# Softmax reciprocals spread over partitions through a small table in memory, in the attention stage of a macaron block

## The chip, the core and the metric

The kernel runs on one core of a Trainium2 chip. The core has TensorE (PE, matrix multiplies into PSUM), VectorE (DVE), ScalarE (ACT), GpSimd (POOL), and SyncE (SP), which here issues nearly all DMAs. The engines run side by side, each through its own list of instructions in order, and meet only at semaphores. The metric is the device time of one execution in microseconds (us).

## The reference, cut to what matters

```python
x = x + 0.5 * ffn(layernorm(x))      # 8 experts, top-1 routing, 4096 tokens of 128
x = x + attention(layernorm(x))      # below
x = x + 0.5 * ffn(layernorm(x))

def attention(x, Wq, Wk, Wv, Wo):    # B=16, T=256, D=128, H=16 heads of 64
    q, k, v = x @ Wq, x @ Wk, x @ Wv             # then split into heads
    q, k = rope(q), rope(k)
    attn = softmax(q @ k.T / 8)                  # 256 x 256 for each head and batch
    return (attn @ v) @ Wo
```

Everything is float32. The division by the softmax's sum is the part that this change moves.

## The kernel before, in words

Three stages follow one another: the first expert layer, the attention, the second expert layer. The attention runs from about 174 us to about 922 us of the span. Its unit is a **slot** (b, g): one of 16 batches and one of 8 pairs of heads, 128 slots in all. A slot's work is spread over several slots in time. In slot g, the engines do in this order (a number in brackets says which pair is worked on):

- PE (`pe_slot`): scores(g) (L809); the four transposes of E(g-1) for head 0 (L818); in slots 2, 3, 6 and 7 a projection of V (L798); the wait for V's eviction; the transposes of E(g-1) for head 1; the projection of Q and K of pair g+3 (L792); the output projection (L844) of pair g-4; `pe_turn_recip`, two transposes (L826), and `pe_pv` (L836), P times V, both of pair g-2. Slot 4 has some transposes more (L851, L784).
- ACT (`act_slot`): copy of P times V (g-3) out of PSUM (`act_ot`, L944), eviction of the transposed E (L949), of V (L936), and the exponentials (L956).
- DVE (`dve_slot`): the reciprocals of the softmax's sums of pair g-1 (`dve_recip`, L1049, 128x4 numbers); the row maxima of scores(g) (L1042); `dve_ot` (g-3), the product of P times V by the reciprocals; `dve_rope` (g+3), which writes qk and rot_w (L1035, L1036).
- POOL: `pool_spread` (g-1), which copies 128x4 reciprocals to 128x256; `pool_rot` (g+3), which adds the swapped rotary half to qk (L1138).
- SP (`attention_sync`): nothing but `sp_swap`, in order of pairs: when rope of a pair is done, four DMAs of 64 KB each move rot_w's blocks of 32 partitions to their neighbours' places in w_raw (L1173).

Queries lie on partitions where the sums are made, but on the free axis in P times V. So the reciprocals have to be turned: POOL widens them to 64 equal columns for each head, PE transposes that into the second half of PV_BANK, and DVE multiplies. `pe_turn_recip` also holds the wait by which PE may write PV_BANK again.

P_BANK receives both V's projection and the next Q and K projection. So PE waits for ACT to evict V before `pe_project_qk`.

Every batch after the first runs in hardware loops on PE, ACT and DVE; SP's and POOL's lists are written out.

Of the kernel before, what the change touches and what calls it, by code (L numbers as in the profile page):

```python
# [18 lines left out]
F32 = mybir.dt.float32  # L19
# [7 lines left out]
P = 128  # L27
# [58 lines left out]
def macaron_kernel(nc, x, wq, wk, wv, wo, wr, br, w1, b1, w2, b2, consts, out):  # L86
# [3 lines left out]

    WIDTH = (D, D + 1)
    grouped_x = [nc.dram_tensor(f"grouped_x{k}", [NGP * P, WIDTH[k]], F32).ap() for k in range(PARTS)]
    results = nc.dram_tensor("results", [(PT + NGP) * P, D], F32).ap()
    grouped_y = [nc.dram_tensor(f"grouped_y{k}", [NGP * P, D], F32).ap() for k in range(PARTS)]

    with ExitStack() as ctx:
# [154 lines left out]
        max_set = sem("max_set")  # L251
        exp_set = sem("exp_set")
        recip_set = sem("recip_set")
        spread_set = sem("spread_set")
        ot_out = sem("ot_out")
        et_mm = sem("et_mm")
        et_set = sem("et_set")
        pv_mm = sem("pv_mm")
# [560 lines left out]
                                      E[:, g % 2, x, t, kt * P:(kt + 1) * P], ident)  # L819
            mm.then_inc(et_mm, 1)  # L820

        def pe_turn_recip(pe, b, g):
            pe.wait_ge(spread_set, NP * b + g + 1)
            wait(pe, ot_set, NP * b + g)
            for t in range(QT):
                pe.transpose(bank[PV_BANK][:, SEQ + t * P:SEQ + (t + 1) * P], spread[g % 2][:, t * P:(t + 1) * P], ident)  # L826

        def pe_pv(pe, b, g):
            half, j = g // PAIRS, g % PAIRS
            pe.wait_ge(et_set, HEADS * b + 2 * g + 2)  # L830
            if j == 0:
                pe.wait_ge(v_set, 4 * b + 2 * half + 2)
            for kt in range(QT):
                for x in range(2):
                    i = 2 * j + x
                    mm = pe.matmul(bank[PV_BANK][HEAD * x:HEAD * x + HEAD, 0:SEQ], V[:, half, kt, i * HEAD:(i + 1) * HEAD],  # L836
                                   ET[g % 2][:, x, kt * SEQ:(kt + 1) * SEQ], start=(kt == 0), stop=(kt == QT - 1))
            mm.then_inc(pv_mm, 1)
# [15 lines left out]
        def pe_slot(pe, b, g, first, last):  # L854
            G = NP * b + g
            pe_scores(pe, b, g)
            if g == LEAD + 2 and not last:
                pe.wait_ge(xT_lo_set, b + 2)
            if g == LEAD + 2 and not first:
                pe.wait_ge(wo_added, QT * b)  # L860
            if not (first and g < 1):
                pe_turn_e(pe, *shifted(b, g, -1), 0)
            v = v_slot(g)
            if v and not (last and v[0] == 0):
                pe.wait_ge(rope_w, G + LEAD) if ahead(b, g - 1, last) else None
                pe_project_v(pe, v[0], v[1], P_BANK)
            if v and ahead(b, g, last):
                pe.wait_ge(v_set, 4 * b + g + 1 if g < PAIRS else 4 * b + g - 1)
            elif ahead(b, g, last):
                pe.wait_ge(rope_w, G + LEAD)  # L870
            if not (first and g < 1) and v:
                pe_turn_e(pe, *shifted(b, g, -1), 1)
            if ahead(b, g, last):
                pe_project_qk(pe, *shifted(b, g, LEAD))
            if not (first and g < 1) and not v:
                pe_turn_e(pe, *shifted(b, g, -1), 1)
            if not (first and g < 4):
                pe_wo(pe, *shifted(b, g, -4))
            if g == LEAD + 1:
                pe.wait_ge(et_set, HEADS * b + 2 * g)  # L880
                if not first:
                    pe_turn_wo(pe, b - 1, T_BANK)
                if not last:
                    pe_turn_x(pe, b + 1)
            if not (first and g < 2):
                pe_turn_recip(pe, *shifted(b, g, -2))
                pe_pv(pe, *shifted(b, g, -2))

        def pe_batch(pe, b, first=False, last=False):
# [3 lines left out]
        def attention_tensor(pe):  # L893
            pe.wait_ge(w_lo_set, 1)
            pe_turn_x(pe, 0)
            pe.wait_ge(xT_lo_set, 1)
            pe_project_qk(pe, 0, 0)
            pe_project_v(pe, 0, 0, WO_BANK)
            pe.wait_ge(rope_w, 1)
            pe_project_qk(pe, 0, 1)  # L900
            pe.wait_ge(v_set, 1)
            pe_project_v(pe, 0, 1, WO_BANK)
            pe.wait_ge(rope_w, 2)
            pe_project_qk(pe, 0, 2)
            pe_batch(pe, 0, first=True)
            with pe.Fori(1, BATCH - 1) as b:
                pe_batch(pe, b)
            b = BATCH - 1
            pe_batch(pe, b, last=True)
            pe.wait_ge(exp_set, HEADS * BATCH - 2)  # L910
            turn_rows(pe, ffn[1], 0)
            turn_rows(pe, ffn[1], 1)
            pe_turn_e(pe, b, NP - 1, 0)
            pe_wo(pe, b, NP - 4)
            logits(pe, ffn[1], 0)
            pe_turn_e(pe, b, NP - 1, 1)
            pe_turn_recip(pe, b, NP - 2)
            pe_pv(pe, b, NP - 2)
            pe_wo(pe, b, NP - 3)
            turn_rows(pe, ffn[1], 2)  # L920
            logits(pe, ffn[1], 1)
            pe_turn_recip(pe, b, NP - 1)
            pe_pv(pe, b, NP - 1)
            turn_rows(pe, ffn[1], 3)
            logits(pe, ffn[1], 2)
            pe_wo(pe, b, NP - 2)
            logits(pe, ffn[1], 3)
            pe_wo(pe, b, NP - 1)
            rank(pe, ffn[1], 0)
            pe_turn_wo(pe, b, WO_BANK)  # L930
# [7 lines left out]
        def act_x_hi(act, b):  # L938
            act.wait_ge(xT_mm, b + 1)
            act.activation(xT_hi[:, :], bank[T_BANK][:, 0:SEQ], ACT.Copy).then_inc(xT_hi_set, 1)  # L940

        def act_ot(act, b, g):
            act.wait_ge(pv_mm, NP * b + g + 1)
            act.activation(OT[:, g, :], bank[PV_BANK][:, 0:SEQ], ACT.Copy).then_inc(ot_out, 1)  # L944

        def act_et(act, b, g, x):
            act.wait_ge(et_mm, HEADS * b + 2 * g + x + 1)
# [15 lines left out]
            act.activation(woT[:, :], bank[WO_BANK][:, 0:SEQ], ACT.Copy).then_inc(woT_set, 1)  # L963

        def act_slot(act, b, g, first, last):
            if not (first and g < 3):
                act_ot(act, *shifted(b, g, -3))
            if not (first and g < 1):
                act_et(act, *shifted(b, g, -1), 0)
            v = v_slot(g)  # L970
            if v and not (last and v[0] == 0):
                act_v(act, 4 * b + g if g < PAIRS else 4 * b + g - 2, v[0], v[1], P_BANK)
            act_exp(act, b, g, 0)
            if not (first and g < 1):
                act_et(act, *shifted(b, g, -1), 1)
            if g == LEAD + 1 and not last:
                act_x_hi(act, b + 1)
            act_exp(act, b, g, 1)
            if g == 3 and not first:
                act_wo(act, b - 1)  # L980
            if last and g == 5:
                act_sqrt(act, of_part(0), ffn[1].var_ready, 1, ffn[1].sqrt_ready)
# [5 lines left out]
        def attention_scalar(act):  # L988
# [9 lines left out]
                act_batch(act, b)  # L998
            b = BATCH - 1
            act_batch(act, b, last=True)  # L1000
            act_ot(act, b, NP - 3)
            turned_out(act, ffn[1], 0)
            act_et(act, b, NP - 1, 0)
            turned_out(act, ffn[1], 1)
            act_et(act, b, NP - 1, 1)
            act_ot(act, b, NP - 2)
            turned_out(act, ffn[1], 2)
            act_ot(act, b, NP - 1)
            turned_out(act, ffn[1], 3)
            act_wo(act, b)  # L1010

# [33 lines left out]
        def dve_recip(dve, b, g):  # L1045
            p = g % 2
            dve.wait_ge(exp_set, HEADS * b + 2 * g + 2)
            wait(dve, spread_set, NP * b + g - 1)
            dve.reciprocal(recip[:, p, :, :].rearrange("p t x -> p x t"), total[:, p, :, :]).then_inc(recip_set, 1)  # L1049

        def dve_ot(dve, b, g):
            dve.wait_ge(ot_out, NP * b + g + 1)
            dve.tensor_tensor(OT[:, g, :], bank[PV_BANK][:, SEQ:2 * SEQ], OT[:, g, :], ALU.mult).then_inc(ot_set, 1)

        def dve_wo(dve, b, at):
            dve.wait_ge(wo_turned, b + 1)
# [80 lines left out]
            pair = qk[:, half, j, :, :].rearrange("p k s -> p (k s)")  # L1137
            pool.tensor_tensor(pair, pair, w_raw[:, g % 2, :], ALU.add).then_inc(qk_set, 1)  # L1138

        def pool_spread(pool, b, g):  # L1140
            pool.wait_ge(recip_set, NP * b + g + 1)
            wait(pool, pv_mm, NP * b + g - 1)
            pool.tensor_copy(spread[g % 2].rearrange("p (t x d) -> p t x d", t=QT, x=2),
                             recip[:, g % 2, :, :].unsqueeze(3).to_broadcast([P, QT, 2, HEAD])).then_inc(spread_set, 1)

        def pool_batch(pool, b, first=False, last=False):
            for g in range(NP):
                if not (first and g < 1):
                    pool_spread(pool, *shifted(b, g, -1))
                if first:  # L1150
                    for k in range(2):
                        gather(pool, ffn[0], PT + 2 * g + k)
# [3 lines left out]
        def attention_gpsimd(pool):  # L1156
# [4 lines left out]
            pool_batch(pool, 0, first=True)  # L1161
            for b in range(1, BATCH):
                pool_batch(pool, b, last=b == BATCH - 1)
            pool_spread(pool, BATCH - 1, NP - 1)

        def sp_swap(sp, b, g):
            sp.wait_ge(rope_w, NP * b + g + 1)
            wait(sp, qk_set, NP * b + g - 1)  # L1170
            for n in range(4):
                here, there = 32 * n, 32 * (n ^ 1)
                sp.dma_start(w_raw[there:there + 32, g % 2, :], rot_w[here:here + 32, g % 2, :]  # L1173
                             ).then_inc(swapped[g % SWAPS], 16)

        def attention_sync(sp):
            sp.wait_ge(w_lo_set, 1)
            for b in range(BATCH):
                for g in range(NP):
                    sp_swap(sp, b, g)  # L1180


        def blank_rows(sp, k):
# [105 lines left out]
```

## Time and profile before

| | us |
|---|---|
| median of 3 runs | 1082.88 (1082.84 to 1083.86) |
| the profiled execution's own time | 1082.67 |
| its span in the profile | 1080.8 |
| PE busy | 916.3 (85%) |
| DVE busy | 665.3 (62%) |
| ACT busy | 580.9 (54%) |
| POOL busy | 351.3 (32%) |

The mean granted TensorE clock was 0.969 of full speed. Matmuls overlap in the array, so the length of a group of matmuls is read from the chain of work and not from the sum of their durations. Issuing a DMA keeps SP for a while and is listed as "SPq"; "to landing" runs from the start of that issue until the semaphore that tells of the data's arrival. SP doesn't count as busy, so its load has to be put together from the issues.

### The profile page before, as it was taken

The page shows a single profiled execution, that of the slowest core. Times are in us where ns is not written, and L with a number is a line of the kernel's source. Part 1 is how long each engine was busy: PE and PEld are TensorE (multiplying, and loading weights), DVE is VectorE, ACT ScalarE, POOL GpSimd, SP SyncE. Part 2 cuts the span into 40 slices and gives each one's busy share as a digit, 9 for nine tenths or more (in the row PEclk, how much of TensorE's full clock was granted, in tenths as well). Part 3 has the DMA queues.
Part 4 walks back from the last instruction along what each step waited for, and adds up shares of the span by engine and source line. Part 5 has one row for each costly group of instructions (what it writes and reads, how often), then busy time and mean ns, then how long its engine had stood idle before and what let it go on. Part 6 is the DMA issues. An engine that isn't in the chain of part 4 may idle for free.

```text
span 1080.8 us, 24172 instructions
## 1 busy us (share of the span) xinstructions
PE 916.3 (85%) x6353; PEld 690.8 (64%) x6354; DVE 665.3 (62%) x1920; ACT 580.9 (54%) x1735; POOL 351.3 (32%) x398
## 2 busy tenths in 40 slices
PE   3469997988999887899899998899988998479983
PEld 3459995656666665666666666666666665469873
DVE  6557796646665656555555555555555564667775
ACT  1223342666666665666666666666666666223321
POOL 0572321742222222223222222222222221550472
PEclk9999998999999998999999999999999999579997
DMA  9832321322111121122211211212112120132224
GB/s 240 264 92 64 81 73 48 83 53 50 46 47 48 44 49 34 44 49 49 49 47 41 52 47 47 49 41 52 47 44 49 44 55 1 35 93 63 68 74 137
DMA packets 77546, 70.04 MB, mean 65 GB/s; under 512 B 16928, under 2 KB 55872, under 8 KB 77504
## 3 DMA queue, kind: packets, MB, share of 16 engines
q1 hardware_dynamic: 73152, 60.65, 22.6%
q0 software_dynamic: 4352, 8.94, 2.8%
q8 instruction: 13, 0.21, 0.1%
q14 instruction: 29, 0.24, 0.1%
HBM read 20.21 MB, written 15.77 MB: 33 GB/s over the span
## 4 chain that ended last, share of the span: by engine, by line
PE 70%; issue 7%; ACT 7%; POOL 6%; DVE 6%; DMA 3%; SPq 1%; DVEq 0%; ACTq 0%; POOLq 0%
PE bank L818 13%; PE bank L809 12%; PE bank L836 11%; PE bank L792 6%; PE bank L367 6%; PE bank L346 5%; PE bank L844 4%; PE bank L798 4%; ACT V L936 3%; PE bank L356 3%; PE bank L826 3%; POOL XN L746 2%; ACT E L956 2%; POOL grouped_x L717 2%; POOL results L734 1%
## 5 line engine op out<-in xcount | busy, mean ns | idle before, releaser
L1138 POOL TENSOR_TENSOR qk<-qk,w_raw 128x512 f32<-128x512 f32 x128 | 163.4, 1276 | 524.2 <-DMA w_raw<-rot_w 524.0
L956 ACT ACTIVATE E<-bank,negmax 128x256 f32<-128x256 f32 x512 | 237.0, 473 | 10.3 <-DVE negmax L1042 10.3
L1042 DVE TENSOR_REDUCE negmax<-bank 128x2 f32<-128x512 f32 x256 | 164.9, 686 | 123.5 <-PE bank L809 123.2
L818 PE MATMUL bank<-con,E 128*128 128x128 f32 x1024 | 166.3, 285 | 64.1 <-ACT V L936 53.1
L818 PEld LDWEIGHTS bank<-con,E 128*128 128x128 f32 x1024 | 108.8, 142 | 143.9 <-issue 137.2
L1035 DVE TENSOR_TENSOR qk<-bank,con 128x512 f32<-128x512 f32 x128 | 87.9, 687 | 123.3 <-PE bank L792 121.5
L809 PE MATMUL bank<-qk 64*128 64x256 f32 x1024 | 148.2, 409 | 2.6 <-POOL qk L1138 2.6
L633 DVE TENSOR_SCALAR shared<-bank,b_col 128x128 f32<-128x128 f32 x384 | 108.1, 344 | 37.5 <-PE bank L356 32.2
L459 ACT ACTIVATE shared<-bank 128x512 f32<-128x512 f32 x96 | 57.3, 597 | 133.5 <-PE bank L346 132.1
L809 PEld LDWEIGHTS bank<-qk 64*128 64x128 f32 x1024 | 89.7, 189 | 58.1 <-issue 44.3
L949 ACT ACTIVATE ET<-bank 128x512 f32<-128x512 f32 x128 | 76.6, 599 | 85.9 <-PE bank L818 85.9
L949 ACT ACTIVATE w_raw<-bank 128x512 f32<-128x512 f32 x128 | 76.5, 598 | 76.8 <-PE bank L818 76.6
L367 PE MATMUL bank<-W,shared 128*128 x768 | 102.8, 277 | 6.9 <-DVE shared L633 6.4
L956 ACT ACTIVATION_READ_ACCUMULATOR E<-bank,negmax 128x1 f32 x512 | 105.8, 207 | 0.0
L367 PEld LDWEIGHTS bank<-W,shared 128*128 128x128 f32 x768 | 93.3, 192 | 9.9 <-issue 9.8
L717 POOL DMA_INDIRECT grouped_x<-XN,place x64 | 64.6, 1010 | 76.4 <-DVE place L593 57.8
L1036 DVE TENSOR_TENSOR rot_w<-bank,con 128x512 f32<-128x512 f32 x128 | 87.2, 681 | 0.0
L792 PE MATMUL bank<-xT_hi,w_hi 128*128 128x256 f32 x256 | 83.6, 327 | 1.7 <-DVE xT_lo L1026 0.9
L944 ACT ACTIVATE shared<-bank 128x256 f32<-128x256 f32 x128 | 49.1, 384 | 59.1 <-PE bank L836 59.1
L844 PE MATMUL bank<-shared,Wo 128*128 128x256 f32 x256 | 76.5, 381 | 0.0
L746 POOL DMA_INDIRECT XN<-grouped_y,place x48 | 46.2, 962 | 88.3 <-DMA grouped_y<-Y 75.5
L792 PE MATMUL bank<-xT_lo,w_hi 128*128 128x256 f32 x256 | 72.4, 283 | 0.0
(120 smaller groups left out, 1560.0 us busy)
## 6 DMA issues: line engine op xcount, KB each, us to landing
w_raw<-rot_w SPq DMA_DIRECT2D x512, 64.0 KB, 2.0
grouped_y<-Y SPq DMA_DIRECT2D x72, 64.0 KB, 1.6
XG<-grouped_x SPq DMA_DIRECT2D x48, 64.5 KB, 1.9
XG<-grouped_x SPq DMA_DIRECT2D x48, 64.0 KB, 1.9
X<-in_x SPq DMA_DIRECT2D x4, 512.0 KB, 7.2
out<-X SPq DMA_DIRECT2D x8, 256.0 KB, 4.1
grouped_x<-blank SPq DMA_DIRECT2D x1, 1548.0 KB, 20.1
grouped_x<-blank SPq DMA_DIRECT2D x1, 1536.0 KB, 9.0
```

The lines of the kernel that those rows point to most:

```text
L367: mm = pe.matmul(bank[5 + p][:, 0:D], HT[:, p, c, :], W2[:, bass.ds(e2 * (FC * D) + c * D, D)], start=(c == 0), stop=(c == FC - 1))
L633: ins = dve.tensor_scalar(HT[:, p, c, :], bank[3 + p][:, c * P:(c + 1) * P], b1_col[:, bass.ds(e * FC + c, 1)], 0.0, ALU.add, ALU.max)
L792: mm = pe.matmul(bank[P_BANK][:, kind * SEQ:(kind + 1) * SEQ], ws[:, 2 * kind + half, cols], xs[:, :], start=(a == 0), stop=(a == 2))
L809: mm = pe.matmul(bank[2 * p + x][:, t * SEQ:(t + 1) * SEQ], qk[rows, half, j, 0, t * P:(t + 1) * P], qk[rows, half, j, 1, :], start=True, ...
L818: mm = pe.transpose(bank[T_BANK][:, kt * SEQ + t * P:kt * SEQ + (t + 1) * P], E[:, g % 2, x, t, kt * P:(kt + 1) * P], ident)
L836: mm = pe.matmul(bank[PV_BANK][HEAD * x:HEAD * x + HEAD, 0:SEQ], V[:, half, kt, i * HEAD:(i + 1) * HEAD], ET[g % 2][:, x, kt * SEQ:(kt + 1 ...
L844: mm = pe.matmul(bank[WO_BANK][:, 0:SEQ], Wo[:, g, :], OT[:, g, :], start=(g == 0), stop=(g == NP - 1))
L949: act.activation(ET[g % 2][:, x, :], bank[T_BANK][:, :], ACT.Copy).then_inc(et_set, 1)
L956: ins = act.activation(E[:, p, x, t, :], bank[2 * p + x][:, t * SEQ:(t + 1) * SEQ], ACT.Exp, bias=negmax[:, p, x, t:t + 1], accum_out=tota ...
L1035: dve.tensor_tensor(qk[:, half, j, :, :].rearrange("p k s -> p (k s)"), bank[P_BANK][:, :], cos_t, ALU.mult)
L1042: dve.tensor_reduce(negmax[:, p, x, :], bank[2 * p + x][:, :].rearrange("p (t s) -> p t s", t=QT), AX.X, ALU.max, negate=True).then_inc(ma ...
L1138: pool.tensor_tensor(pair, pair, w_raw[:, g % 2, :], ALU.add).then_inc(qk_set, 1)
```

## The change

- A small table in memory, `recip_rows`, 4 rows of 128 numbers, in two copies.
- SP gets a new step, `sp_spread` (b, g). It waits for `recip_set`, issues one DMA that writes the 128x4 reciprocals into the table with the two axes exchanged (512 numbers of 4 bytes), waits until that DMA has landed, and issues two DMAs that read the table's rows back into `spread`, each to 64 partitions (two runs of 512 bytes for each partition). It also waits for `ot_set`, since `spread` has two copies.
- In SP's list, slot g now holds `sp_spread` (g-1) and then `sp_swap` (g+3); the first three swaps stand ahead. Before it held only `sp_swap` (g).
- `pool_spread`, `pe_turn_recip` and `act_ot` are gone. `dve_ot` now reads P times V straight from PSUM and `spread` from SBUF, and waits for `pv_mm` and `spread_in`. The wait for `ot_set` moves to `pe_pv`.
- `dve_recip` waits for the table's write of two pairs before.
- In the slots that project V, the second group of transposes of E moves ahead of the wait for V's eviction.

```diff
+    recip_rows = [nc.dram_tensor(f"recip_rows{k}", [2 * QT, P], F32).ap() for k in range(2)]
...
-        def pe_turn_recip(pe, b, g):
-            pe.wait_ge(spread_set, NP * b + g + 1)
-            wait(pe, ot_set, NP * b + g)
-            for t in range(QT):
-                pe.transpose(bank[PV_BANK][:, SEQ + t * P:SEQ + (t + 1) * P], spread[g % 2][:, t * P:(t + 1) * P], ident)
-
         def pe_pv(pe, b, g):
             half, j = g // PAIRS, g % PAIRS
             pe.wait_ge(et_set, HEADS * b + 2 * g + 2)
+            wait(pe, ot_set, NP * b + g)
...
                 pe_project_v(pe, v[0], v[1], P_BANK)
+            if not (first and g < 1) and v:
+                pe_turn_e(pe, *shifted(b, g, -1), 1)
             if v and ahead(b, g, last):
                 pe.wait_ge(v_set, 4 * b + g + 1 if g < PAIRS else 4 * b + g - 1)
             elif ahead(b, g, last):
                 pe.wait_ge(rope_w, G + LEAD)
-            if not (first and g < 1) and v:
-                pe_turn_e(pe, *shifted(b, g, -1), 1)
...
-                pe_turn_recip(pe, *shifted(b, g, -2))
                 pe_pv(pe, *shifted(b, g, -2))
...
-        def act_ot(act, b, g):
-            act.wait_ge(pv_mm, NP * b + g + 1)
-            act.activation(OT[:, g, :], bank[PV_BANK][:, 0:SEQ], ACT.Copy).then_inc(ot_out, 1)
...
         def dve_recip(dve, b, g):
             p = g % 2
             dve.wait_ge(exp_set, HEADS * b + 2 * g + 2)
-            wait(dve, spread_set, NP * b + g - 1)
+            if not (isinstance(b, int) and NP * b + g < 2):
+                ob, og = shifted(b, g, -2)
+                dve.wait_ge(recip_out[og % SWAPS], 16 * (NP // SWAPS * ob + og // SWAPS + 1))
...
         def dve_ot(dve, b, g):
-            dve.wait_ge(ot_out, NP * b + g + 1)
-            dve.tensor_tensor(OT[:, g, :], bank[PV_BANK][:, SEQ:2 * SEQ], OT[:, g, :], ALU.mult).then_inc(ot_set, 1)
+            dve.wait_ge(pv_mm, NP * b + g + 1)
+            dve.wait_ge(spread_in[g % SWAPS], 32 * (NP // SWAPS * b + g // SWAPS + 1))
+            dve.tensor_tensor(OT[:, g, :], bank[PV_BANK][:, 0:SEQ], spread[g % 2], ALU.mult).then_inc(ot_set, 1)
...
-        def pool_spread(pool, b, g):
-            pool.wait_ge(recip_set, NP * b + g + 1)
-            wait(pool, pv_mm, NP * b + g - 1)
-            pool.tensor_copy(spread[g % 2].rearrange("p (t x d) -> p t x d", t=QT, x=2),
-                             recip[:, g % 2, :, :].unsqueeze(3).to_broadcast([P, QT, 2, HEAD])).then_inc(spread_set, 1)
...
+        def sp_spread(sp, b, g):
+            done = NP // SWAPS * b + g // SWAPS
+            sp.wait_ge(recip_set, NP * b + g + 1)
+            wait(sp, spread_in[(g - 2) % SWAPS], 32 * (NP // SWAPS * shifted(b, g, -2)[0] + shifted(b, g, -2)[1] // SWAPS + 1))
+            sp.dma_start(recip_rows[g % 2].rearrange("n q -> q n"), recip[:, g % 2, :, :].rearrange("q t x -> q (t x)"),
+                         allow_slow_non_contiguous=True).then_inc(recip_out[g % SWAPS], 16)
+            sp.wait_ge(recip_out[g % SWAPS], 16 * (done + 1))
+            wait(sp, ot_set, NP * b + g - 1)
+            for x in range(2):
+                sp.dma_start(spread[g % 2][HEAD * x:HEAD * x + HEAD, :].rearrange("p (t q) -> p t q", t=QT),
+                             recip_rows[g % 2][x::2, :].unsqueeze(0).to_broadcast([HEAD, QT, P])).then_inc(spread_in[g % SWAPS], 16)
+
         def attention_sync(sp):
             sp.wait_ge(w_lo_set, 1)
+            for g in range(LEAD):
+                sp_swap(sp, 0, g)
             for b in range(BATCH):
                 for g in range(NP):
-                    sp_swap(sp, b, g)
+                    if b or g:
+                        sp_spread(sp, *shifted(b, g, -1))
+                    if b < BATCH - 1 or g + LEAD < NP:
+                        sp_swap(sp, *shifted(b, g, LEAD))
+            sp_spread(sp, BATCH - 1, NP - 1)
```

## Rows read from the trace of the kernel before

**Rows 1.** The page: busy time, and lines of the chain that ended last.

```profile
PE 916.3 (85%) x6353; PEld 690.8 (64%) x6354; DVE 665.3 (62%) x1920; ACT 580.9 (54%) x1735; POOL 351.3 (32%) x398
...
PE bank L818 13%; PE bank L809 12%; PE bank L836 11%; PE bank L792 6%; PE bank L367 6%; PE bank L346 5%; PE bank L844 4%; PE bank L798 4%; ACT V L936 3%; PE bank L356 3%; PE bank L826 3%; POOL XN L746 2%; ACT E L956 2%; POOL grouped_x L717 2%; POOL results L734 1%
```

**Rows 2.** The chain in order of time, one V slot: start, length, what.

```profile
500.24 0.61 ACT V L936
500.85 0.23 issue
501.08 0.63 PE bank L818 x4
...
502.84 0.22 PE bank L826 x2
```

**Rows 3.** Waits: of PE, and of SP: total, times, longest.

```profile
PE bank L818 <- ACT V L936: 53.1, 62, 0.9
...
SPq L1173 <- DVE rot_w L1036: 390.5, 125, 6.9
```

**Rows 4.** Timeline of SP, POOL and PE: one swap until the scores.

```profile
508.03 0.51 SPq L1173 DMA_DIRECT2D w_raw<-rot_w  x1
...
509.85 0.59 SPq L1173 DMA_DIRECT2D w_raw<-rot_w  x1
...
511.90 1.27 POOL L1138 TENSOR_TENSOR qk<-qk,w_raw 128x512 f32<-128x512 f32 x1 [2.56 <-DMA w_raw<-rot_w]
...
513.54 1.13 PE L809 MATMUL bank<-qk 64*128 64x256 f32 x8
```

**Rows 5.** Timeline of PE: slot 4 of two batches, eight apart.

```profile
529.80 0.44 PE L851 MATMUL bank<-con,woT 128*128 128x128 f32 x2 [0.25 <-ACT w_raw L949]
...
887.88 0.44 PE L851 MATMUL bank<-con,woT 128*128 128x128 f32 x2 [0.25 <-ACT w_raw L949]
```

**Rows 6.** DMA issues: count, KB each, us from issue to landing.

```profile
w_raw<-rot_w SPq DMA_DIRECT2D x512, 64.0 KB, 2.0
grouped_y<-Y SPq DMA_DIRECT2D x72, 64.0 KB, 1.6
...
XG<-grouped_x SPq DMA_DIRECT2D x48, 64.0 KB, 1.9
...
grouped_x<-con SPq DMA_DIRECT2D x1, 12.0 KB, 6.1
```

**Rows 7.** SP's issues of three lines: duration in ns, minimum, median, maximum.

```profile
L279 SPq DMA_DIRECT2D XG<-grouped_x x96: 327/337/452, 60.3 to 1050.1; - x96
...
L1198 SPq DMA_DIRECT2D br_all<-in_br x1: 433/433/433, 8.8 to 8.8; - x1
...
L1215 SPq DMA_DIRECT2D grouped_x<-con x1: 584/584/584, 890.5 to 890.5; - x1
```

**Rows 8.** DMA packets from 892 to 893 us, during L1215's transfer.

```profile
DMA packets 1702, 0.01 MB, mean 7 GB/s; under 512 B 1702, under 2 KB 1702, under 8 KB 1702
```

**Rows 9.** Timeline: first batch, and the end of the attention stage.

```profile
186.62 0.68 DVE L1036 TENSOR_TENSOR rot_w<-bank,con 128x512 f32<-128x512 f32 x1
...
229.40 0.18 DVE L1049 RECIPROCAL recip<-total 128x4 f32<-128x4 f32 x1 [4.28 <-DMA XN<-grouped_y,place]
...
902.26 2.08 PE L809 MATMUL bank<-qk 64*128 64x256 f32 x8
...
908.37 0.18 DVE L1049 RECIPROCAL recip<-total 128x4 f32<-128x4 f32 x1 [2.36 <-ACT E L956]
...
921.54 0.38 PE L851 MATMUL bank<-con,woT 128*128 128x128 f32 x2
...
926.26 1.03 POOL L717 DMA_INDIRECT grouped_x<-XN,place  x1 [17.25 <-DVE place L593]
```

**Rows 10.** Windows: window, length, busy time by engine, then the clock.

```profile
898.00:901.00 3.00, 0.20 (x2) 0.20 (x2) 3.00 (x11) 1.24 (x5) 0.40 (x1) 1.00 0.00 0
...
902.00:903.00 1.00, 1.00 (x8) 0.66 (x6) 0.79 (x4) 0.57 (x3) 0.15 (x1) 0.50 0.00 0
```

More of the change, by code:

```diff
@@ L253, in macaron_kernel @@
         recip_set = sem("recip_set")
-        spread_set = sem("spread_set")
-        ot_out = sem("ot_out")
+        recip_out = [sem(f"recip_out{n}") for n in range(4)]
+        spread_in = [sem(f"spread_in{n}") for n in range(4)]
         et_mm = sem("et_mm")
@@ L916, in attention_tensor @@
             pe_turn_e(pe, b, NP - 1, 1)
-            pe_turn_recip(pe, b, NP - 2)
             pe_pv(pe, b, NP - 2)
@@ L921, in attention_tensor @@
             logits(pe, ffn[1], 1)
-            pe_turn_recip(pe, b, NP - 1)
             pe_pv(pe, b, NP - 1)
@@ L965, in act_slot @@
         def act_slot(act, b, g, first, last):
-            if not (first and g < 3):
-                act_ot(act, *shifted(b, g, -3))
             if not (first and g < 1):
@@ L1000, in attention_scalar @@
             act_batch(act, b, last=True)
-            act_ot(act, b, NP - 3)
             turned_out(act, ffn[1], 0)
@@ L1005, in attention_scalar @@
             act_et(act, b, NP - 1, 1)
-            act_ot(act, b, NP - 2)
             turned_out(act, ffn[1], 2)
-            act_ot(act, b, NP - 1)
             turned_out(act, ffn[1], 3)
@@ L1138, in pool_rot @@
             pool.tensor_tensor(pair, pair, w_raw[:, g % 2, :], ALU.add).then_inc(qk_set, 1)
-        def pool_spread(pool, b, g):
-            pool.wait_ge(recip_set, NP * b + g + 1)
-            wait(pool, pv_mm, NP * b + g - 1)
-            pool.tensor_copy(spread[g % 2].rearrange("p (t x d) -> p t x d", t=QT, x=2),
-                             recip[:, g % 2, :, :].unsqueeze(3).to_broadcast([P, QT, 2, HEAD])).then_inc(spread_set, 1)
         def pool_batch(pool, b, first=False, last=False):
             for g in range(NP):
-                if not (first and g < 1):
-                    pool_spread(pool, *shifted(b, g, -1))
                 if first:
@@ L1163, in attention_gpsimd @@
                 pool_batch(pool, b, last=b == BATCH - 1)
-            pool_spread(pool, BATCH - 1, NP - 1)
         def sp_swap(sp, b, g):
```

## The prediction, made before the changed kernel ran

> **What bounds the kernel now.** I read the page first. PE is busy for 85% of the span, no other engine for more than 64%, and the chain that ended last is mostly PE lines [rows 1]. The chain in order of time, in the middle of the attention, then says what a slot is made of: PE work end to end, with one wait. In a slot that projects V, PE stands for V's eviction (0.61 us) and for 0.23 us of issue behind it, 0.84 us [rows 2]; the waits list has this 62 times, 53.1 us in all [rows 3]. A batch of eight slots takes (887.88 - 529.80) / 8 = 44.76 us [rows 5], 5.6 us a slot.
>
> The third view is SP's queue, as the new work goes there. SP now waits 390.5 us for rope to finish [rows 3], so it has room. One swap is four issues, from 508.03 to 509.85 + 0.59 = 510.44, 2.41 us of SP's time [rows 4]. They are not free: SP's time counts by issues, and not by bytes.
>
> **What is taken off PE.** The two transposes of the reciprocals hold the chain for 0.22 us [rows 2], not the two durations that the page's sums would suggest. 128 x 0.22 = 28 us. In a V slot the four transposes of E, 0.63 us [rows 2], now run during the eviction of V, so of 0.84 us some 0.2 stay: 62 x 0.63 = 39 us. Together 67 us, or for a batch 8 x 0.22 + 4 x 0.63 = 4.28 us: 44.76 would become 40.5, or 5.06 a slot. ACT loses a copy and POOL a copy in each slot. Neither bounds a slot, so I count nothing. DVE's product stays one instruction of the same 256 columns with one operand in PSUM: nothing. The wait for `ot_set` moves past two short transposes and is met by the same DVE instruction: nothing. All these hold only while PE is the bound.
>
> **What is put on SP.** SP's list is in order, and `sp_spread` contains a round trip: the write to the table must land before the reads are issued, and behind the reads stand the next swap's four issues, whatever the state of rope. While it waits for the landing, SP can do nothing else. So one slot costs SP, however early its inputs are there:
>
> - The write, issue to landing: W.
> - Waking and the two reads: 0.05 + 2 x (0.43 + 0.05) = 1.0 us. The nearest row is a read from memory broadcast over partitions, 433 ns; plain reads of 128 rows take 337 ns [rows 7], the swaps up to 590 ns [rows 4]. That bounds the two reads by 0.8 and 1.3 us. Their landing is not waited for by SP.
> - The swap: 2.41 and one gap of 0.04 to what follows, 2.45 us [rows 4], plus 0.05 for its waits.
>
> That is W + 3.5 us. The trace has no write of 512 scattered numbers, but it has one of the same kind: 12 KB, 3072 numbers of 4 bytes to memory, 6.1 us to landing [rows 6], with 1702 packets in one microsecond at its height [rows 8]: a packet for each number. The Trainium skill, page "DMA: Bandwidth & Descriptors", section "Rules for kernel authors", says that a strided last dimension becomes one descriptor per element; the trace agrees, 1702 packets carrying about 0.01 MB.
>
> From below, a dense 64 KB store lands in 1.6 us [rows 6]. Between the two rows, per number: (6.1 - 1.6) / 3072 x 512 = 0.75, W = 2.35 us. From above: at 1702 packets per us the 3072 were gone 1.8 us after they started, and the rest of the 6.1 us is start and tail; if none of that shrinks with the count, W = 6.1 - 1.8 + 0.3 = 4.6 us. I take W = 2.5: the tail of the large one looks like writes queued at the memory, which go with the count, and I add a little because here all 512 land within 2 KB, close together. SP's time for a slot is then **6.0 us** (4.9 to 8.4 with all bounds at one end), against PE's 5.06. SP becomes the bound, and PE's gain of 67 us vanishes into waiting.
>
> Can the queue run ahead to hide it? No. Swap and rope run three slots ahead, and that lead is used up once; then each PE slot waits for `qk`, which POOL makes after the swap has landed. What is late next is scores(g+3), then everything behind it. DVE's `dve_ot` and `dve_rope` also wait for SP, but for steps which are over by then, since the loop over two steps (landing, rope, swap: 2.0 + 1.4 + 2.45) is shorter than two of 6.0.
>
> **The sum.** SP's first full step starts when rope of pair 3 is done and swapped: 186.62 + 0.68 + 2.45 = 189.8 [rows 9]. 124 steps of 6.0 follow until the last swap is issued: 933.8. From the last issue's end to the scores it takes 513.54 - 510.44 = 3.1 us [rows 4]: 936.9. From the last scores to the stage's last transposes PE took 921.54 - 902.26 = 19.3 us [rows 9], less two pairs of removed transposes, 18.8. I add 2 us for a wait that doesn't hide: in the first batch POOL's last gathers stand behind a `pool_rot` that is later now, and DVE stands for them already (4.28 us) [rows 9]. The stage ends at 957.7 and not at 921.5, 36.2 us later. Against the profiled execution's own time, 1082.7 + 36.2 = **1119 us**; the median of the runs shown is 0.2 above that execution, which changes nothing.
>
> The break-even is a step of 5.71 us, (921.5 - 189.8 - 3.1 - 18.8 - 2) / 124, or W = 2.2 us. Each 0.1 us on the step is 12.4 us of time. Two moved things are hidden: the last `sp_spread` runs after the last reciprocals, about 3.5 us behind 908.37, well ahead of PE's last P times V; and the 12 KB write, formerly issued at 890.5 and now behind that spread (908.4 + 3.5 + 6.1 = 918.0), is wanted by POOL only at 926.26 [rows 9], all of them later by the same shift.
>
> **Rivals.**
> - *A small write pays only a fixed share.* If W is 2.0 as for a swap [rows 6], the step is 5.5 us, still SP's bound but under the break-even: 124 x 0.2 = 25 us less than before, 1058 us. For it speaks that 512 packets need only 0.3 us at the rate of [rows 8]. Against it stand the 6.1 us. The same page of the Trainium skill, section "Anatomy of one DMA", gives a fixed 2.0 us plus bytes over 436 GB/s, made for the GpSimd path; by an estimate from it this write of 2 KB would take 2.0 us, and the sum would be this rival's. The trace doesn't agree for scattered numbers: 12 KB took 6.1.
> - *SP is hidden and PE stays the bound.* 1082.7 - 67 = 1016 us. It needs a step under 5.06, so W under 1.6, below the fastest row [rows 6], and would mean that I misjudge what holds SP.
> - *The tail of scattered writes doesn't shrink, or writes that lie close hinder each other.* At W = 4.6 the step is 8.1 us and the stage ends 189.8 + 1004.4 + 3.1 + 18.8 + 2 = 1218: 1379 us. Beyond W = 3.1 I count it as this case.
> - *The clock.* After 3 us of hardly any PE work the granted clock went from 1.00 to 0.50 [rows 10]. PE would stand a good half microsecond to 1.5 us a slot, about as long as the present stands of 0.84, with which the mean clock of the execution is 0.969; I give it nothing of its own, and it would add to the case above.
>
> **How the numbers follow.** My forecast, a step of 5.72 to 6.6 us: 0.57, its own range 1085 to 1193. The small write at its fixed share: 0.15. PE the bound: 0.08. The long write: 0.20, of which about 0.11 lies above a step of 7.0, 1243 us. The point is the likeliest, 1119. The range goes from 1048 to 1243. What a measurement of this kernel can tell from no change is 0.2%, about 2 us. Faster 0.21 (the two first rivals, less what falls inside that band), same 0.03, slower 0.76.
>
> **What the changed profile would show.** SP's waits for `rot_w` (390.5 us) nearly gone, and in their place waits of SP on its own write, about 2 us x 127. A period of the L851 transposes of 48 us for a batch and not 44.8 or 40.5. PE idle, before L809, for POOL's qk, in most slots; PE's share of the span under 80%. The write's landing in the list of DMA issues is the disputed number, 2.5 us. The stand for V's eviction falls from 53 us to below 15 either way. What would make me wrong: a landing under 2.2 us; reads or swaps that issue faster when the queue is full; or SP still waiting for `recip` or rope in most slots, which would say that it isn't the bound.

## The result, and the profile after

The changed kernel takes 2045.61 us (median of 4 runs, 2044.43 to 2046.79) against 1082.86 us. The ratio is 1.889, 95% interval 1.886 to 1.892. I had forecast slower, 1119 us, with a range up to 1243: the sign and the place were right, the size was wrong by a factor of 27 (962.8 us more instead of 36).

The page of the changed kernel, with the lines that answer to [rows 1]: busy time, the clock in 40 slices, the chain that ended last, and DMA issues.

```profile
PE 1206.1 (59%) x6097; PEld 841.4 (41%) x6098; DVE 674.2 (33%) x1920; ACT 539.4 (26%) x1607; POOL 307.1 (15%) x270
...
PEclk9999667777777776777777777667777777665798
...
DMA 59%; SPq 22%; PE 9%; issue 4%; DVE 2%; POOL 2%; DVEq 0%; ACT 0%; POOLq 0%
...
w_raw<-rot_w SPq DMA_DIRECT2D x512, 64.0 KB, 2.4
XG<-recip_rows SPq DMA_DIRECT2D x256, 64.0 KB, 3.8
...
recip_rows<-recip SPq DMA_DIRECT2D x128, 2.0 KB, 8.8
```

The chain is no longer PE's: 81% of it are DMAs and SP's issues. The last line has the culprit: the smallest DMA of the attention, 2 KB, takes 8.8 us to land. The forecast had 2.5.

Next SP's waits, and all issues of the new write (L1158): durations in ns, first and last start, then landing.

```profile
SPq L1163 <- DMA recip_rows<-recip: 1103.5, 128, 11.1
...
SPq L1147 <- DVE rot_w L1020: 4.6, 1, 4.6
```

```profile
L1158 SPq DMA_DIRECT2D recip_rows<-recip x128: 361/528/2337, 190.0 to 1862.3; - x128
...
DMA to landing us min/median/max: 8.3/8.8/11.7
```

SP hardly waits for rope (390.5 us before, [rows 3]); it waits for its own write, 1103.5 us. From its first and last start comes SP's step: (1862.3 - 190.0) / 127 = 13.17 us. The chain in order of time of the changed kernel shows one such step without a gap:

```profile
801.59 9.01 DMA recip_rows<-recip
810.62 0.63 SPq L1163
...
811.30 0.61 SPq L1163
...
812.01 0.56 SPq L1151
...
814.58 8.60 DMA recip_rows<-recip
```

From 810.62 to 814.58 are 3.96 us for the two reads and the four issues of the swap. Forecast was 3.5. The rest is the write.

The DMA packets of that same write, in the windows 802 to 803 and 803 to 810 us:

```profile
DMA packets 557, 0.07 MB, mean 68 GB/s; under 512 B 525, under 2 KB 525, under 8 KB 557
...
DMA packets 19, 0.00 MB, mean 0 GB/s; under 512 B 19, under 2 KB 19, under 8 KB 19
```

Nearly all of the 512 packets have started by 803, at a rate like that of [rows 8]. Then there are 7 us with 19 small packets in all, and only at 810.6 is the write reported as landed. So the long time is neither issue nor queue nor packets; it is the completion. What the completion itself waits for, no view shows.

What waits for that on the other engines, the waits of PE, and the one of DVE behind the first of them:

```profile
PE bank L832 <- DVE shared L1040: 522.8, 105, 18.6
PE bank L832 <- issue: 81.2, 17, 6.4
...
PE bank L810 <- POOL qk L1125: 61.1, 53, 7.2
...
PE bank L793 <- ACT V L929: 3.6, 16, 0.3
```

```profile
DVE shared L1040 <- DMA XG<-recip_rows: 375.1, 123, 18.4
```

PE stands ahead of P times V (L832) for the product of the pair before, and the product waits for `spread` (XG in the rows). The stands for V are gone, 53.1 us before [rows 3] and 3.6 now, and nothing is gained by it. The clock's tenths are 6 and 7 in most slices, where the mean before was 0.969. PE idles about 5 us in a slot now: from 810.3 to 815.6 it had no matmul at all, and in the 4.4 us after that the granted clock was 0.50, the lower of its two levels (1.2 GHz). The scores of a pair took 2.08 us there and not 1.13 [rows 4]. That this costs little is read from the chain, in which PE has 9%; no run has the clock alone changed.

### The profile page after: what moved, and what is told of

Same layout as the page of the kernel before. It is cut to its first block, busy times and chain, and to the rows that moved or that the text cites. A ratio compares the mean times of both kernels' runs of the same rounds, so it can differ in the third digit from the quotient of the medians.

```text
span 2042.6 us, 23899 instructions
## 1 busy us (share of the span) xinstructions
PE 1206.1 (59%) x6097; PEld 841.4 (41%) x6098; DVE 674.2 (33%) x1920; ACT 539.4 (26%) x1607; POOL 307.1 (15%) x270
## 4 chain that ended last, share of the span: by engine, by line
DMA 59%; SPq 22%; PE 9%; issue 4%; DVE 2%; POOL 2%; DVEq 0%; ACT 0%; POOLq 0%
DMA recip_rows<-recip 57%; SPq L1151 14%; SPq L1163 8%; PE bank L368 3%; PE bank L347 3%; PE bank L357 2%; POOL grouped_x L718 1%; POOL results L735 1%; POOL XN L747 1%; PE bank L410 1%; DMA XG<-recip_rows 1%; PE bank L396 0%; PE bank L326 0%; DMA X<-in_x 0%; DVE XN L503 0%
## 5 line engine op out<-in xcount | busy, mean ns | idle before, releaser
L832 PE MATMUL bank<-w_raw,V 128*64 128x256 f32 x512 | 119.9, 615 | 329.7 <-DVE shared L1040 329.7
L810 PE MATMUL bank<-qk 64*128 64x256 f32 x1024 | 253.1, 642 | 61.1 <-POOL qk L1125 61.1
L832 PE MATMUL bank<-ET,V 128*64 128x256 f32 x512 | 122.7, 628 | 274.3 <-DVE shared L1040 193.1
L1035 DVE RECIPROCAL recip<-total 128x4 f32<-128x4 f32 x128 | 22.8, 178 | 735.6 <-DMA recip_rows<-recip 711.2
L819 PE MATMUL bank<-con,E 128*128 128x128 f32 x1024 | 216.4, 349 | 11.6 <-ACT w_raw L938 4.7
L810 PEld LDWEIGHTS bank<-qk 64*128 64x128 f32 x1024 | 146.9, 311 | 177.4 <-POOL qk L1125 129.6
L832 PEld LDWEIGHTS bank<-w_raw,V 128*64 128x64 f32 x512 | 51.0, 206 | 374.7 <-issue 293.0
L819 PEld LDWEIGHTS bank<-con,E 128*128 128x128 f32 x1024 | 149.2, 179 | 116.0 <-issue 114.5
L832 PEld LDWEIGHTS bank<-ET,V 128*64 128x64 f32 x512 | 51.3, 211 | 319.7 <-issue 220.9
L1040 DVE TENSOR_TENSOR shared<-bank,XG 128x256 f32<-128x256 f32 x128 | 54.3, 425 | 375.1 <-DMA XG<-recip_rows 375.1
L460 ACT ACTIVATE shared<-bank 128x512 f32<-128x512 f32 x96 | 57.3, 597 | 133.1 <-PE bank L347 128.7
```

Of the source, the lines that this page charges most:

```text
L810: mm = pe.matmul(bank[2 * p + x][:, t * SEQ:(t + 1) * SEQ], qk[rows, half, j, 0, t * P:(t + 1) * P], qk[rows, half, j, 1, :], start=True, ...
L819: mm = pe.transpose(bank[T_BANK][:, kt * SEQ + t * P:kt * SEQ + (t + 1) * P], E[:, g % 2, x, t, kt * P:(kt + 1) * P], ident)
```

## The experiments

Unless said otherwise, an experiment is the changed kernel with the edit shown. SP's step is worked out as above, (last start - first start) / 127 of the write's issues.

**1. The moved wait for V alone,** on the kernel before.

```diff
+            if not (first and g < 1) and v:
+                pe_turn_e(pe, *shifted(b, g, -1), 1)
             if v and ahead(b, g, last):
                 pe.wait_ge(v_set, 4 * b + g + 1 if g < PAIRS else 4 * b + g - 1)
...
-            if not (first and g < 1) and v:
-                pe_turn_e(pe, *shifted(b, g, -1), 1)
```

Expected: 

> The kernel before with one part of the change alone: in slots that project V, the second group of transposes of E stands ahead of the wait for V's eviction. The reciprocals go their old way. Theory (PE is the bound, the transposes of 0.63 us fill a stand of 0.84 us): 62 slots x 0.63 = 39 us less, 1044 us; the stands of L818 for V (53 us) give place to about 0.2 us each. Rival (ACT or DVE becomes the bound at once, since the order of evictions shifts): less than half of that, over 1063 us.

Measured: 1051.64 us against 1082.0, ratio 0.972 (0.970 to 0.973), 30.4 us less. The chain in order of time, a V slot:

```profile
499.92 0.70 PE bank L798 x3
500.62 0.08 issue
500.70 0.63 PE bank L818 x4
501.33 0.95 PE bank L792 x6
```

The projection of Q and K took 0.71 us where nothing held it (a slot without V, at 516.91), so 0.24 are left of the stand for V, and 0.08 stand ahead of the transposes. 0.84 have become 0.32: 62 x 0.52 = 32 us. This part of the change is good by itself.

**2. Without the write.** The table is filled once and only read; the wait of `dve_recip` for the write goes too.

```diff
+            for k in range(2):
+                sp.dma_start(recip_rows[k], ones[0:2 * QT, :]).then_inc(table_in, 16)
...
-            sp.dma_start(recip_rows[g % 2].rearrange("n q -> q n"), ...).then_inc(recip_out[g % SWAPS], 16)
-            sp.wait_ge(recip_out[g % SWAPS], 16 * (done + 1))
```

Expected: 

> The changed kernel without the table's write in each slot: the table is filled once, with ones, and only read back, so the division by the softmax's sum is left out of the result. Theory (the round trip through the write is all that costs): SP needs 13.17 - 9.23 = 3.9 us for a slot, PE is the bound again at about 5.1, and the whole gives PE's gain of 67 us: 1016 us. Rival (the two reads, their landing of 3.8 us, or the six DMAs of a slot on one queue already bind): a step over 5.6 us, 1080 us or more.

Measured: 1024.7 us, ratio 0.946 (0.944 to 0.948). SP's largest waits of this run:

```profile
SPq L768 <- DVE shared L1038: 93.8, 118, 7.0
SPq L1149 <- DVE rot_w L1021: 73.4, 63, 2.0
```

SP waits for DVE again, so it isn't the bound. Everything of the change but the write is worth 57.3 us. Less the 30.4 of experiment 1, 27 us are left, 0.21 us in each of 128 slots. I put them down to the two transposes, for which the forecast had 28; no run takes these out alone. The 1020.9 us between this run and the changed kernel hang on one DMA of 2 KB.

**3 and 5. The same 512 numbers, farther apart,** and the control. Both write to a table that nobody reads.

```diff
+    recip_pad = [nc.dram_tensor(f"recip_pad{k}", [2 * QT, P * 16], F32).ap() for k in range(2)]
...
+            sp.dma_start(recip_pad[g % 2].rearrange("n (q s) -> q n s", s=16)[:, :, 0], ...)      # experiment 3
...
+            sp.dma_start(recip_dense[g % 2].rearrange("n q -> q n"), ...)                         # experiment 5
```

Expected of 3: 

> The changed kernel, writing the same 512 numbers of 4 bytes, but each 64 bytes from the next, into a table 16 times as wide that nobody reads; the reads come from a table filled once with ones (the division is left out). Theory (writes that share a 64-byte line wait for one another at the memory): landing 2.4 to 3 us, a step of 6.4 to 7 us, 1200 to 1280 us. Rival (a long tail belongs to any DMA of 4-byte writes): landing stays 8 to 9 us, about 2045 us.

Expected of 5: 

> The changed kernel with its write as it is, 512 numbers of 4 bytes into 2 KB, but into a table that nobody reads; the reads come from another one, filled once with ones (the division is left out). It is the control of the run with one number for each 64 bytes. Theory (the writes hold up one another): landing 8.8 to 9.2 us as in the changed kernel, about 2045 us. Rival (it was the reading back of the same rows that the write collided with): landing 2.1 to 2.6 us, about 1156 us.

Measured: 1155.97 us with 64 bytes from number to number, 2028.55 us dense (one run each). The write's issues and landing, experiment 3:

```profile
L1160 SPq DMA_DIRECT2D recip_pad<-recip x128: 354/528/592, 190.6 to 982.4; - x128
...
DMA to landing us min/median/max: 1.9/2.1/3.3
```

and experiment 5:

```profile
L1160 SPq DMA_DIRECT2D recip_dense<-recip x128: 354/528/594, 189.6 to 1845.8; - x128
...
DMA to landing us min/median/max: 8.2/8.6/11.4
```

Same count, same packets, same issue time of 528 ns: 2.1 us against 8.6. The steps are 6.23 and 13.04 us. The two ran on different chips, but experiment 7 below, with 32 bytes from number to number, ran on the chip of experiment 5 and took 1158.26 us. This settles it: what takes the landing from 2.1 to 8.6 us is that the numbers lie close, and not their being 512, or of 4 bytes, or the table being read back. Experiment 3 is also the step that I had predicted, a landing near 2.5 us and a step near 6, and its time lies inside my range.

**4. The swap ahead of the landing.**

```diff
+        def sp_read(sp, b, g):
+            done = NP // SWAPS * b + g // SWAPS
             sp.wait_ge(recip_out[g % SWAPS], 16 * (done + 1))
...
                         sp_swap(sp, *shifted(b, g, LEAD))
+                    if b or g:
+                        sp_read(sp, *shifted(b, g, -1))
```

`sp_spread`, ahead of the swap, keeps only the wait for `recip_set` and the write.

Expected: 

> The changed kernel, computing all of it, with SP's list in another order: the write, then the swap's four issues, then the wait for the landing and the two reads. Theory (SP's list is in order and its step is the sum of its parts, of which the swap can lie under the landing): the step goes from 13.2 to 13.2 - 2.45 = 10.7 us, 124 x 2.45 = 304 us less, about 1741 us. Rival (the write's landing is long because something else is queued ahead of it, so it grows when swaps are issued behind it; or a chain of DVE and PE binds): over 1900 us.

Measured: 1826.01 us (one run), 220 us less than the changed kernel and not 304. Its DMA issues, and the starts of the write:

```profile
w_raw<-rot_w SPq DMA_DIRECT2D x512, 64.0 KB, 7.4
...
recip_rows<-recip SPq DMA_DIRECT2D x128, 2.0 KB, 9.5
```

```profile
L1157 SPq DMA_DIRECT2D recip_rows<-recip x128: 354/540/2701, 189.4 to 1642.7; - x128
```

The swap does lie under the landing now, so SP's list is what adds up. The step is 11.44 us, 1.73 less than 13.17 and not 2.45, because the write lands 0.7 us later (9.5): a part of the rival was right too, and the time lies between the 1741 and the 1900 us of the two. The swaps issued behind the write land after 7.4 us instead of 2.4. SP had issued all four within 3.1 us of the write's start, so their completion came about when the write's did, though SP itself doesn't wait for it. The Trainium skill, page "DMA: Bandwidth & Descriptors", section "Queues, rings and completion order", says that a semaphore's increment lands only after every earlier write of that DMA engine; by that rule the swaps must show this, and the run agrees.

**6 to 10. What "close" means.** As the control, with other sizes and distances.

```diff
+            sp.dma_start(recip_half[g % 2].rearrange("n q -> q n"), recip[:, g % 2, 0, :], ...)        # 6: half of them
+            sp.dma_start(recip_pad[g % 2].rearrange("n (q s) -> q n s", s=8)[:, :, 0], ...)            # 7; s=4: 9; s=2: 10
+            sp.dma_start(recip_q[g % 2], recip[:, g % 2, :, :].rearrange("q t x -> q (t x)"))          # 8: runs of 16 bytes
```

Expected of 6: 

> As the control, but only half of the reciprocals are written, 256 numbers into 1 KB, still 16 to each 64 bytes (the reads come from the table of ones; the division is left out). Theory A (all close writes go one after the other, 7 us for 512, 14 ns each): landing 1.7 + 3.5 = 5.2 us, a step of 9.2 us, about 1530 us. Theory B (each 64-byte line has its own queue, and the lines run side by side): 16 writes for a line as before, landing 8.8 us, about 2000 us.

Expected of 7: 

> As the run with one number for each 64 bytes, but one for each 32 bytes, two to a 64-byte line (the division is left out). If the unit in which writes hinder each other is 64 bytes or more, two meet in a line: one more turn of about 7 / 16 = 0.4 us, landing 2.5 to 2.8 us, 1190 to 1215 us. If it is 32 bytes or less: landing 2.1 to 2.3 us, about 1156 us. If closeness counts by the size of the whole table (now 16 KB and not 32): between these and the changed kernel's 8.8.

Expected of 8: 

> As the control, the same 2 KB but with the numbers of one partition side by side, so that 128 runs of 16 bytes are written and not 512 of 4 (nobody reads them; the division is left out). Theory (the count of writes to one line is what costs, four now and not 16): landing 1.5 + 7 / 4 = 3.3 us, a step of 7.2 us, about 1280 us. Rival (it is the 2 KB as such, or 64 bytes written by several DMA engines): landing stays over 6 us, over 1600 us.

Expected of 9: 

> As the run with one number for each 32 bytes (landing 2.2 us), but one for each 16 bytes (the division is left out). Theory A (writes hinder each other inside 32 bytes, each further one by about 7 / 7 = 1 us, the dense table having eight): two in 32 bytes, landing 3.1 us, about 1267 us. Theory B (inside 64 bytes, and only when many are in a line; four runs of 16 bytes in a line cost nothing): landing 2.2 to 2.4 us, about 1160 us.

Expected of 10: 

> The same with one number for each 8 bytes, four in 32 and eight in 64 (the division is left out). Theory A (linear in the writes that meet in 32 bytes): landing 5 us, about 1510 us. Theory B (a threshold in a line of 64): anything between 3 and 8.6 us, and then not on A's straight line through 3.1 us for pitch 16 and 8.6 us for the dense table.

| run | numbers, distance | landing, median us | SP's step | time |
|---|---|---|---|---|
| 3 | 512, 64 bytes | 2.1 | 6.23 | 1155.97 |
| 7 | 512, 32 bytes | 2.2 | 6.29 | 1158.26 |
| 9 | 512, 16 bytes | 2.8 | 6.80 | 1227.41 |
| 10 | 512, 8 bytes | 4.0 | 7.81 | 1356.13 |
| 5 | 512, 4 bytes | 8.6 | 13.04 | 2028.55 |
| 6 | 256, 4 bytes | 8.2 | 12.36 | 1940.78 |
| 8 | 128 runs of 16 bytes, 2 KB | 1.6 | 5.86 | 1105.71 |

Each time is that of one run.

The last two rows in the profile's own words, experiment 6:

```profile
L1160 SPq DMA_DIRECT2D recip_half<-recip x128: 354/528/592, 189.6 to 1759.7; - x128
...
DMA to landing us min/median/max: 7.5/8.2/10.7
```

and experiment 8:

```profile
L1160 SPq DMA_DIRECT2D recip_q<-recip x128: 314/526/1382, 189.5 to 933.2; - x128
...
DMA to landing us min/median/max: 1.6/1.6/3.5
```

Half the numbers at the same density save 0.4 us of 8.6, where one queue for all of them would have brought 5.2. So the writes don't go one after another through a single place; how crowded they lie decides. Over the landing of 2.1 us, the excess is 0.1, 0.7, 1.9 and 6.5 us for 2, 4, 8 and 16 numbers in 64 bytes. That isn't my straight line (3.1 us for experiment 9 was near, 5 us for experiment 10 was not), and a threshold that leaves experiment 9 at 2.2 to 2.4 us isn't there either (my other theory's "anything between 3 and 8.6 us" for experiment 10 fits its 4.0, but could hardly have missed): from 4 numbers on, each doubling takes the excess to about three times. The rows come from three chips (3; 5 to 8; 9 and 10), and an excess of 0.1 us is too small to be read across them.

Runs of 16 bytes that fill the 2 KB as fully landed in 1.6 us: experiment 8 missed my 3.3 us by half, on the good side. It has four writes in 64 bytes, as experiment 9 has (2.8 us), but 128 in all and not 512, so count and size of a piece changed together there. Which unit the memory holds up isn't shown by these runs, as every table is filled evenly. Experiment 7's 2.2 us lies where I had put a unit of 32 bytes or less, but an excess of 0.1 us can as well be the start of the same curve. Nor is it shown why close writes hinder one another.

**11, 13 and 14. The wait for V put back** into the changed kernel (the edit of experiment 1, reversed), and the changed kernel again as control.

Expected of 11: 

> The changed kernel with the second group of transposes of E back behind the wait for V's eviction; it computes all of it. Theory (SP binds, PE waits for POOL's qk and for the products in any case, so the moved wait is worth nothing in the changed kernel): within 10 us of 2045 us. Rival (PE's work is in series with SP's step somewhere in a slot): 62 x 0.63 = 39 us more, or twice that at the lower clock.

Expected of 13: 

> The kernel of the eleventh run once more, now beside the changed kernel itself. Theory (SP binds, and the 58 us between the eleventh run and the changed kernel are another execution's landing of the same write, 8.8 against 9.2 us on average): within 10 us of the changed kernel in this call, and the two landings within 0.1 us. Rival (the moved wait really costs here, through the order in which writes and PE's or ScalarE's work fall): 40 to 60 us faster than the changed kernel in this call, with a landing shorter by 0.4 us.

Expected of 14: 

> The changed kernel itself, as the control of the run beside it. If the landing of the dense write differs from one chip or execution to another, this comes out away from 2045 us and near the run with the wait put back; if not, 2044 to 2047 us.

Measured: 1987.81 us in run 11, 58 us less than the changed kernel and outside my 10 us. On one chip side by side: 2081.44 us with the wait put back and 2080.89 us for the changed kernel (ratios to before 1.922, 1.918 to 1.927, and 1.924, 1.917 to 1.931). So the moved wait is worth nothing there, as SP binds. What varies is the dense write itself: its median landing was 8.4 us in run 11, 8.8 in the first run of the changed kernel and 9.0 in runs 13 and 14, with steps of 12.73, 13.17, 13.44 and 13.50 us, while the kernel before stayed within 1079 to 1085 us throughout. Executions of one kernel taken together agree far better (2044.43 to 2046.79 us for the changed kernel at first, 2080.12 to 2088.84 later). Run 11 was on another chip than runs 13 and 14; whether the chip or the table's place in memory makes the difference isn't shown.

**12. Runs of 16 bytes, issued by ScalarE.** Everything is computed.

```diff
+        def act_write(act, b, g):                                   # at the head of each act_slot, for pair g-1
+            act.wait_ge(recip_set, NP * b + g + 1)
...
+            act.dma_start(recip_q[g % 2], recip[:, g % 2, :, :].rearrange("q t x -> q (t x)")).then_inc(recip_out[g % SWAPS], 16)
...
+            for x in range(2):                                      # SP, after the landing
+                sp.dma_start(spread[g % 2][HEAD * x:HEAD * x + HEAD, 0:2 * QT * P - 1],
+                             recip_q[g % 2].rearrange("(a q) n -> a (q n)", a=1)[:, x:x + 2 * QT * P - 1].to_broadcast([HEAD, 2 * QT * P - 1])
+                             ).then_inc(spread_in[g % SWAPS], 16)
...
+                              spread[g % 2].rearrange("p (q t x) -> p t q x", t=QT, x=2)[:, :, :, 0], ALU.mult).then_inc(ot_set, 1)
```

Expected: 

> A version of the change that computes all of it: the table holds one partition's four numbers side by side, so it is written in 128 runs of 16 bytes (landing 1.6 us when tried alone); ScalarE issues that write ahead of its eviction of E; SP only waits for the landing and reads back, now runs of 2044 bytes for each of 64 partitions, shifted by one number for the second head; VectorE picks every fourth number. Theory (SP's step is then 2.45 + 1.4 + 0.1 = 4 us without any round trip of its own, PE is the bound at about 5.1): as without the write at all, 1025 us, up to 1035 us for ScalarE's extra issue of 0.4 to 0.5 us. Rival (the strided product on VectorE, or the doubled bytes read, or ScalarE at its issue binds): over 1052 us, no better than the moved wait alone.

Measured: 1028.57 us, ratio 0.950 (0.948 to 0.953): faster than before, and than experiment 1. SP's waits, and two lines of the groups between 250 and 850 us:

```profile
SPq L768 <- DVE shared L1051: 114.2, 113, 7.2
...
SPq L1163 <- DVE rot_w L1031: 65.0, 61, 1.3
...
SPq L1171 <- DMA recip_q<-recip: 18.3, 24, 2.0
```

```profile
L1051 DVE TENSOR_TENSOR shared<-bank,spread_odd 128x256 f32<-128x256 f32 x58 | 35.4, 610 | 0.0
L1051 DVE TENSOR_TENSOR shared<-bank,XG 128x256 f32<-128x256 f32 x57 | 34.8, 611 | 0.0
```

SP has room again: it waits for DVE, and for the write's landing only 18.3 us in all. The layout alone wouldn't do this. In experiment 8, with the same runs of 16 bytes but with SP issuing the write and standing for its landing, the step was 5.86 us and the time 1105.71, slower than the kernel before. The product that picks every fourth number takes 610 ns instead of 425, hidden while PE binds. The doubled bytes read and ScalarE's issue of 0.33 us are hidden nearly as well: the time is 3.9 us above that of experiment 2.

## Why the prediction was wrong, by its own steps

- **What bounds before, and what comes off PE** (67 us): right in kind, a sixth too high. The moved wait gave 30 us (forecast 39, because 0.32 us of the stand stays and not 0.2), and 27 us are left for the transposes (forecast 28), together 57.3 us in experiment 2.
- **SP becomes the bound, as its step contains a round trip:** right. The step is the sum of the write's landing, two reads and the swap, back to back, and PE's gain vanished. I priced what stands beside the landing at 3.5 us; it is 3.96, as each read's issue took about 0.62 us and not 0.43. With 1.39 us up to the next issue, the two reads are outside the 1.3 that I had as their upper bound: the nearest rows had neither their shape nor their price.
- **W, the write's landing: this step failed.** I took 2.5 us, with 4.6 as the upper bound, from the only scattered write in the trace, 3072 numbers in 6.1 us [rows 6]. That write puts its numbers 516 bytes apart (one column of rows of 129 numbers), and the table puts 16 into 64 bytes. I had seen that "all 512 land within 2 KB, close together", and added only a little for it. The write landed after 8.8 us. Experiment 3, with the numbers 64 bytes apart, landed in 2.1 us: the scaling by count (2.35) was good for that case, while the bound held nothing for density, which is worth 6.5 us. With 124 steps behind it, each microsecond of W is 124.
- **Where PE stands:** I had expected it ahead of the scores, for POOL's qk, and had counted the moved wait for `ot_set` at nothing, as `dve_ot` would only need steps that are over by then. That failed too. `dve_ot` waits for the reads 123 times, 375.1 us, and PE ahead of P times V 522.8 us, against 61.1 ahead of the scores. It didn't change the time, as SP sets the step either way.
- **The rival "writes that lie close hinder each other"** named the mechanism, at 0.20, but priced it with the tail of the large scattered write, at 1379 us. The right time lay beyond all the cases.
- **The rival of a small write at the fixed share** (1058 us): the landing was 2.1 us with distance, but then the step is still 6.23 us, for the reads.
- **The sum's frame:** 189.8 + 124 x 13.17 + 3.1 + 18.8 + 2 = 1846.8 for the stage's end, and it ended at 1883.7. The last three spreads, which I counted as hidden, aren't at this W: the last write starts at 1862.3, after 127 steps and not 124. The start of the frame was good, 190.0 us against 189.8.
- **The clock:** it did fall, to 0.746 on average, as PE stands about 5 us a slot and not 0.5 to 1.5. The chain, 81% DMAs and SP's issues, leaves it little to decide.

The Trainium skill, page "DMA: Bandwidth & Descriptors", section "Specifications", says that below 512 bytes a transfer is done by read-modify-write. No run here shows that step. It would fit small writes that hold one another up where they share a stretch of memory, but the size of a piece doesn't sort the runs by itself: all these writes are under 512 bytes, and they landed in 2.1 us at a distance, in 8.6 us close together, and in 1.6 us as runs of 16 bytes, like a dense 64 KB store [rows 6]. That read-modify-write is the cause is argued and not shown.

## What to carry to other kernels

A DMA that exchanges axes writes single numbers, and its price can't be had from its bytes. Count matters (3072 spaced numbers took 6.1 us, 512 took 2.1), and here it mattered more how many of them fall close together (8.6 us): lay the table out so that what one partition writes is one run, and let the reader pick with a stride. Let another queue issue the write early, so that the busy one doesn't stand for its landing; the layout alone left experiment 8 slower than the kernel before. (A crowded write issued early wasn't tried.) Price a landing that an in-order queue waits for by everything queued behind it in each round, and take a row for it only if count, size of a piece and distance of the pieces all match. When a change mixes a good part with a bad one, run the parts alone: the moved wait gave 30 us at once.

## What the runs showed of the hardware that was not expected

- 512 packets of 4 bytes had all but a few started 1.4 us after the write's issue began, and the completion came more than 7 us later with next to no traffic in between. The DMA engines count as idle during that time, so such a wait doesn't show in any busy figure.
- The excess grows faster than the crowding: 0.1, 0.7, 1.9 and 6.5 us for 2, 4, 8 and 16 numbers in 64 bytes; 128 dense runs of 16 bytes landed in 1.6 us.
- The slow landing carries over to other DMAs: the swaps' median landing was 7.4 us behind the write and 2.0 before. Once it even met one that was issued ahead. At the end of the changed kernel, a read issued 0.7 us before the last write took 11.00 us to land, as this line of the chain shows; the last write took 11.7, and the median of the reads is 3.8.

```profile
1861.62 11.00 DMA XG<-recip_rows
```

- The dense write's landing differed from one measurement to another, 8.4 to 9.0 us, and moved the whole by 93 us (1987.81 to 2080.89), where the kernel before moved by 6.
